# The passage from attention to feed: tile 0 transposed a round earlier, its wide products dealt out singly, VectorE's work reordered

## What was changed

On TensorE the transpose of tile 0 moves from `turn` into the round of the last scores; `routed_up` is split into `w1_up` and `w3_up`, which stand apart in `turn` for tiles 0 and 1; the last rounds' transposes of exponentials wait for the copy of x3t as well. On VectorE and GpSimd the merged passage is replaced by a `turn` written out, in which the statistics of tile 0 come a round earlier, its normalisation stands ahead of the last scores' addition, and its logits, comparisons and gates come ahead of other work. ScalarE copies tile 0 in the last scores' round. The feed behind the passage keeps its order.

```diff
 # GpSimd
-            merged(cross, 7, attend, MERGE + 2, 2, gate, FEED - 1, 2)
+            def turn():
+                inverse_root(0)
+                attend(TILES - 1, TILES - 1, lambda k: TILES - 1 - k < TILES)
+                inverse_root(1)
+                attend(TILES, TILES, lambda k: TILES - k < TILES)
+                attend(TILES + 1, TILES + 1, lambda k: TILES + 1 - k < TILES)
+
+            merged(cross, 7, attend, MERGE + 2, -1)
+            turn()
+            for i in range(2, TILES + 2):
+                if i < TILES:
+                    inverse_root(i)
+                gate(i - 2)
 # ScalarE, attend (behind the copy of the values) and turn
+                if is_step(i, TILES - 1):
+                    keep_normal(0)
...
-                keep_normal(0)
+                keep_normal(1)
                 attend(TILES + 1, TILES + 1, lambda k: TILES + 1 - k < TILES)
                 activate(0)
                 keep_context(TILES - 3)
-                keep_normal(1)
 # VectorE, attend and turn (statistics, moments, variance, normal, logits, compared, ahead,
 # ranked, sided, gated, shared_hidden, routed_hidden are the parts of the feed before)
                 if on(4):
                     normalise(i - 4)
+                if is_step(i, TILES - 1):
+                    normal(0)
...
                 if on(6):
                     residual(i - 6)
+                if is_step(i, TILES - 2):
+                    statistics(0)
+                    moments(0)
+                    variance(0)
+            def turn():
+                attend(TILES - 1, TILES - 1, lambda k: TILES - 1 - k < TILES)
+                statistics(1)
+                moments(1)
+                variance(1)
+                attend(TILES, TILES, lambda k: TILES - k < TILES)
+                normal(1)
+                logits(0)
+                compared(0)
+                ahead(0)
+                attend(TILES + 1, TILES + 1, lambda k: TILES + 1 - k < TILES)
+                ranked(0)
+                sided(0)
+                statistics(2)
+                moments(2)
+                variance(2)
+                normalise(TILES - 2)
+                gated(0)
+                normalise(TILES - 1)
+                residual(TILES - 4)
+                normal(2)
+                logits(1)
+                shared_hidden(0)
+                routed_hidden(0)
+                compared(1)
+                residual(TILES - 3)
+                ahead(1)
+                statistics(3)
+                ranked(1)
+                moments(3)
+                sided(1)
+                variance(3)
+                gated(1)
-            merged(cross, 9, attend, MERGE + 2, 2, feed, FEED - 1, 5)
+            merged(cross, 9, attend, MERGE + 2, -1)
+            turn()
+            for i in range(TURN, TILES + 5):
+                feed(i)
 # TensorE, weights_turned, attend and turn
+                if t >= TILES - 3:
+                    pe.wait_ge(x3t_done, 1 if t < TILES - 1 else 2)
...
                 if on(0):
                     scores(j)
+                if is_step(j, TILES - 1):
+                    pe.wait_ge(et_done, TILES - 3)
+                    normal_turned(0)
                 if on(5):
                     context_turned(j - 5, j - 6 if on(7) else 0)
...
-                pe.wait_ge(et_done, TILES - 1)
-                normal_turned(0)
-                context_turned(TILES - 4, TILES - 5)
                 pe.wait_ge(late_weights_in, 16)
                 pe.wait_ge(sc_done, TILES)
                 shared_up(0)
+                context_turned(TILES - 5, TILES - 6)
+                weights_turned(TILES - 2)
+                projected(TILES - 6, TILES - 4)
+                w1_up(0)
+                summed(TILES - 3)
+                pe.wait_ge(et_done, TILES - 1)
+                normal_turned(1)
+                w3_up(0)
+                context_turned(TILES - 4, TILES - 5)
                 weights_turned(TILES - 1)
                 projected(TILES - 5, TILES - 3)
                 summed(TILES - 2)
-                routed_up(0)
-                pe.wait_ge(et_done, TILES)
-                normal_turned(1)
                 summed(TILES - 1)
                 context_turned(TILES - 3, TILES - 4)
                 pe.wait_ge(cn_done, TILES)
                 shared_up(1)
                 projected(TILES - 4, TILES - 2)
-                routed_up(1)
+                w1_up(1)
+                pe.wait_ge(et_done, TILES)
+                w3_up(1)
...
-            merged(cross, POS_AT, attend, MERGE, 1)
+            merged(cross, POS_AT, attend, MERGE, 0)
```

More of the change, by code:

```diff
@@ L480, in attend, with inverse_root, gate @@
                                        mx[:, slot, :].unsqueeze(2).broadcast_to([P, HEADS, S]), ALU.subtract).then_inc(z_done, 1)
[L482 to L490, removed]
-            merged(cross, 7, attend, MERGE + 2, 2, gate, FEED - 1, 2)
+            def inverse_root(t):
+                k = t % 2
+                pool.wait_ge(ve3_done, t + 1)
+                pool.tensor_tensor(rs3[:, k:k + 1], ve3[:, k:k + 1], half[:], ALU.pow).then_inc(rs3_done, 1)
+            def gate(t):
+                k = t % 2
+                pool.wait_ge(sg_done, t + 1)
+                pool.wait_ge(gates_done, t + 1)
+                pool.tensor_tensor(sgg[:, k, :].rearrange("p (e n) -> p e n", e=EXPERTS), sg[:, k, 0:FR].rearrange("p (e n) -> p e n", e=EXPERTS),
+                                   gates[:, k, :].unsqueeze(2).broadcast_to([P, EXPERTS, HID]), ALU.mult).then_inc(sgg_done, 1)
+            def turn():
[10 more added lines that the diff above has]
+                gate(i - 2)
         @block.scalar
@@ L807, in attend, with tail_out, normal @@
                     residual(i - 6)
-            def feed(i, slot, on):
-                other = (slot + 1) % 2
-                L = lg[:, slot, :]
+                if is_step(i, TILES - 2):
+                    statistics(0)
+                    moments(0)
+                    variance(0)
+            def tail_out(t):
+                dve.wait_ge(f_ps, t + 1)
+                dve.tensor_tensor(at(x_all, t), bank[5][:, 0:D], at(x_all, t), ALU.add).then_inc(x_out, 1)
+            def normal(t):
+                k = t % 2
+                if t >= 2:
+                    dve.wait_ge(x3t_ps, t - 1)
+                dve.wait_ge(rs3_done, t + 1)
+                dve.tensor_scalar(x3[:, k, :], at(x_all, t), mv3[:, k, 0:1], rs3[:, k:k + 1], ALU.subtract, ALU.mult).then_inc(x3_done, 1)
@@ new lines, in statistics, with moments, variance @@
+            def statistics(t):
+                dve.wait_ge(x_att, t + 1)
+                dve.bn_stats(st3[:, t % 2, :], at(x_all, t)).then_inc(st3_done, 1)
+            def moments(t):
+                dve.wait_ge(st3_done, t + 1)
+                dve.nop(nofuse=True)
+                dve.bn_aggr(mv3[:, t % 2, :], st3[:, t % 2, :]).then_inc(mv3_done, 1)
+            def variance(t):
+                if t >= 2:
+                    dve.wait_ge(rs3_done, t - 1)
+                dve.wait_ge(mv3_done, t + 1)
+                dve.tensor_scalar(ve3[:, t % 2:t % 2 + 1], mv3[:, t % 2, 1:2], 1.0, EPS, ALU.mult, ALU.add).then_inc(ve3_done, 1)
@@ new lines, in logits, with shared_hidden, compared @@
+            def logits(t):
+                dve.wait_ge(shared_ps, t + 1)
+                dve.tensor_tensor(lg[:, t % 2, :], bank[2 + 2 * (t % 2)][:, 0:EXPERTS], ROW("rb"), ALU.add).then_inc(lg_done, 1)
+            def shared_hidden(t):
+                if t >= 2:
+                    dve.wait_ge(ht_ps, t - 1)
+                dve.wait_ge(sg_done, t + 1)
+                dve.tensor_tensor(hh[:, t % 2, FR:FF], bank[2 + 2 * (t % 2)][:, EXPERTS + FS:SW], sg[:, t % 2, FR:FF], ALU.mult)
+            def compared(t):
+                k = t % 2
+                L = lg[:, k, :]
@@ L812, in feed @@
                 mine = L.unsqueeze(2).broadcast_to([P, EXPERTS, EXPERTS])
                 theirs = L.unsqueeze(1).broadcast_to([P, EXPERTS, EXPERTS])
[L814 to L817, removed]
-                    residual(TILES - 2)
[L819 to L842, removed]
@@ L843, in feed @@
-                if is_step(i, 4):
-                    residual(TILES - 1)
[L845 to L885, removed]
@@ L886, in feed @@
-                if is_step(i, 2):
-                    residual(TILES - 4)
-            merged(cross, 9, attend, MERGE + 2, 2, feed, FEED - 1, 5)
+                dve.wait_ge(lg_done, t + 1)
+                dve.nop(nofuse=True)
+                dve.max(m8[:, k, :], L).then_inc(m8_done, 1)
+                dve.tensor_tensor(cmp_eq[:, k], theirs, mine, ALU.is_equal).then_inc(eq_done, 1)
+                dve.wait_ge(m8_done, t + 1)
+                dve.tensor_tensor(dz[:, k:k + 1], m8[:, k, 0:1], m8[:, k, 1:2], ALU.subtract).then_inc(dz_done, 1)
@@ new lines, in compared, with routed_hidden @@
+                dve.tensor_tensor(cmp_gt[:, k], theirs, mine, ALU.is_gt).then_inc(gt_done, 1)
```

(67 more changed lines are left out.)

## The program it belongs to

```python
x = x + xattn(layernorm(x), ctx, ctx, mask)      # scores not softmaxed; output normalised
x = x + attn(layernorm(x))                       # 16 heads of 8, relative positions, softmax
x = x + ffn(layernorm(x))                        # x: 128 x 32 x 128

def ffn(x):
    logits = xf @ router_w + router_b            # 8 experts
    topk_vals, topk_idx = top_k(logits, 2)
    gates = softmax(sparse)                      # -inf outside of the two
    routed = [silu(xf @ w1[e]) * (xf @ w3[e]) @ w2[e] for e in range(8)]
    shared = [silu(xf @ s1[e]) * (xf @ s3[e]) @ s2[e] for e in range(2)]
    return sum(gates[e] * routed[e]) + sum(shared)
```

## Baseline

| what | value |
|---|---|
| time, median of 3 (range) | 455.01 us (453.96 to 455.9) |
| profiled execution: its time, its span | 454.47 us, 452.7 us |
| TensorE busy | 423.4 us, 94% of the span |
| VectorE busy | 350.8 us, 77% |
| GpSimd busy | 244.8 us, 54% |
| ScalarE busy | 218.4 us, 48% |
| granted TensorE clock, mean | 0.985 of full speed |
| chain that ended last | PE 86%, DVE 5%, issue 3%, ACT 2%, DMA 2%, POOL 1% |

### Profiler output for the unedited kernel

How to read it: one execution, slowest core, us unless ns; L and a number is a source line. 1 busy time by engine, 2 the same in 40 slices (tenths; PEclk the granted TensorE clock), 3 DMA queues, 4 the chain that set the end, 5 groups by cost and what they waited for, 6 DMA issues and landing times.

```text
span 452.7 us, 18919 instructions
## 1 busy us (share of the span) xinstructions
PE 423.4 (94%) x7202; PEld 332.9 (74%) x7202; DVE 350.8 (77%) x1457; ACT 218.4 (48%) x613; POOL 244.8 (54%) x465
## 2 busy tenths in 40 slices
PE   6999999999999999998779898888899999999996
PEld 6888999988888888886445566655577777667774
DVE  6788788876786677766556578877799999999994
ACT  1113444444544454444467677767444444444442
POOL 6656666666555655564466577776244333444331
PEclk9999999999999999999789999999999999999999
DMA  4886333344444579443155564300000000000000
GB/s 145 262 233 189 100 100 100 97 133 129 127 146 148 137 188 264 152 121 73 48 166 171 147 172 129 98 4 4 0 20 18 13 20 17 20 19 15 17 17 25
DMA packets 50409, 45.09 MB, mean 100 GB/s; under 512 B 3792, under 2 KB 42384, under 8 KB 50192
## 3 DMA queue, kind: packets, MB, share of 16 engines
q1 hardware_dynamic: 49920, 43.79, 33.6%
q10 hardware_dynamic: 400, 0.10, 0.1%
HBM read 31.19 MB, written 10.58 MB: 92 GB/s over the span
## 4 chain that ended last, share of the span: by engine, by line
PE 86%; DVE 5%; issue 3%; ACT 2%; DMA 2%; POOL 1%; SPq 0%; ACTq 0%; DVEq 0%
PE psum L1123 8%; PE psum L985 6%; PE psum L1107 6%; PE psum L1108 6%; PE psum L914 6%; PE psum L915 6%; PE psum L1016 4%; PE psum L1035 4%; PE psum L1057 4%; PE psum L1115 4%; PE psum L1102 3%; PE psum L981 3%; PE psum L1065 3%; PE psum L996 3%; PE psum L965 3%
## 5 line engine op out<-in xcount | busy, mean ns | idle before, releaser
L485 POOL TENSOR_TENSOR arena<-arena,half 128x1 f32<-128x1 f32 x32 | 17.5, 548 | 76.5 <-DVE arena L875 76.5
L914 PE MATMUL psum<-arena 128*128 128x129 f32 x256 | 49.8, 276 | 0.3 <-DMA arena<-piece_scratch 0.3
L915 PE MATMUL psum<-arena 128*128 128x129 f32 x256 | 49.5, 274 | 0.0
L757 DVE SCALAR_TENSOR_TENSOR arena<-row_sb,arena,psum 128x128 f32<-128x128 f32 x128 | 36.8, 381 | 15.5 <-PE psum L985 15.5
L479 POOL TENSOR_TENSOR arena<-arena 128x512 f32<-128x512 f32 x32 | 33.5, 1047 | 26.0 <-POOL v_blk L320 12.3
L431 POOL TENSOR_TENSOR arena<-arena,half 128x1 f32<-128x1 f32 x32 | 17.5, 548 | 50.6 <-DVE arena L716 50.6
L508 ACT ACTIVATE pos_st<-psum 128x512 f32<-128x512 f32 x32 | 19.1, 597 | 52.7 <-PE psum L1016 52.6
L1123 PE MATMUL psum<-w_sb,arena 128*128 128x128 f32 x320 | 41.2, 275 | 2.0 <-ACT arena L588 1.7
L1123 PEld LDWEIGHTS psum<-w_sb,arena 128*128 128x128 f32 x320 | 38.4, 192 | 4.6 <-ACT arena L588 2.2
L914 PEld LDWEIGHTS psum<-arena 128*128 128x128 f32 x256 | 40.4, 198 | 0.5 <-DMA arena<-piece_scratch 0.5
L915 PEld LDWEIGHTS psum<-arena 128*128 128x128 f32 x256 | 38.7, 191 | 0.0
(11 more groups left out here) (149 smaller groups left out, 1223.4 us busy)
## 6 DMA issues: line engine op xcount, KB each, us to landing
arena<-in_ctx_main SPq DMA_DIRECT2D x32, 512.0 KB
pos_scratch<-pos_st SPq DMA_DIRECT2D x32, 256.0 KB, 3.1
pos_sb<-pos_scratch SPq DMA_DIRECT2D x64, 128.0 KB, 2.9
k_blk<-k_all SPq DMA_DIRECT2D x64, 32.0 KB
out_x<-x_all SPq DMA_DIRECT2D x32, 64.0 KB, 1.5
pos_sb<-in_mask SPq DMA_DIRECT2D x1, 1028.0 KB, 5.0
arena<-piece_scratch SPq DMA_DIRECT2D x64, 9.1 KB
w_sb<-in_weights SPq DMA_DIRECT2D x1, 964.0 KB, 7.6
```

The lines of the kernel that those rows point to most:

```text
L757: dve.scalar_tensor_tensor(t_sb[:, slot, b, :], ROW("xbv"), g_sb[:, slot, b, D:GW], t_bank[:, b * D:(b + 1) * D], ALU.mult, ALU.add).then_ ...
L914: mm(o, c_sb[:, slot, b, 0, 0:D], c_sb[:, slot, b, 0, :], start=n == 0, stop=False)
L915: mm(o, c_sb[:, slot, b, 1, 0:D], c_sb[:, slot, b, 1, :], start=False, stop=False)
```

## Timing with the edit

New time over old: 1.0069, so slower.

| what | before | after |
|---|---|---|
| median (range) | 454.45 us (453.22 to 455.9, 6 executions) | 458.39 us (453.52 to 461.4, 6 executions) |
| ratio, 95% interval | | 1.0069 (1.0035 to 1.0102) |
| profiled execution: its time, its span | 454.47 us, 452.7 us | 453.52 us, 451.7 us |
| mean granted clock, profiled execution | 0.985 | 0.985 |
| mean granted clock, the other executions after | | 0.967 to 0.978 |

A forecast was written before the change was run, and what follows sets the result against it. TensorE was taken to set the pace in the feed, so only gaps in the passage ahead could go: 455.0 - 1.3 of removable waits + 0.8 of new wait = 454.5 us, with a range of 452.6 to 456.3 us.

The forecast's parts named there:

- only the passage could change: Ahead of the feed, TensorE is busy 8.30 of 10 us between 310 and 320; only gaps there can go.
- the feed would keep its pace: In the feed stage, TensorE is busy 10.00 of 10 us between 330 and 340 us and its order of work stays.
- 1.3 us of waits as removable: Before the feed: first products' two waits for the transposed tile's copy, 1.0 us, and tile 0's transpose for VectorE, 0.3.
- the new wait ahead of the last scores' addition: Last scores' round: tile 0 is normalised first, the addition comes some 0.6 us later, TensorE's new wait is about 1.3 us.
- partly made good, because later waits on VectorE shrink: After the last scores: of the new wait of about 1.3 us, 0.8 us stays on the path.
- bring the last context's normalisation back to about the same time: On VectorE: filled without gaps from 309.3 us, it starts the last context normalisation at about 318.25, as before.
- The strongest way to a slower end: Last scores' round: new wait goes through whole while VectorE's extra work holds the last sums; about 456.3 us.

## Afterwards

### Why the prediction was wrong

It forecast 454.5 us, with 452.6 to 456.3, and the kernel took 458.4. The main cause has two parts. VectorE's and GpSimd's new order is enough to make the passage from the last scores to the first w2 product some 1.8 us longer at full clock (18.43 us before, 20.20 after; 20.10 and a median of 457.2 us, against 455.0 before, with that order alone and TensorE's and ScalarE's as before). And behind the waits that TensorE then had, the granted clock fell to 0.50, from 2.4 to 1.2 GHz, in one of the two traced executions of the change: the passage took 24.38 us there. The others weren't traced, but with idle products put into these waits, and nothing else changed, the median went from 459.64 to 455.9 us.

- The forecast said that only the passage could change and that the feed would keep its pace. That held: TensorE is busy 10.00 of 10 us from 330 to 340 us before and after, and from the first w2 product to the end the two traces take 125.7 and 125.6 us.
- It counted 1.3 us of waits as removable: those of the first shared products for the copy of the transposed tile (1.0 us) and of tile 0's transpose (0.3 us). They went, and 0.4 us of another with them. This term was right.
- It saw the new wait ahead of the last scores' addition: GpSimd's subtraction, then the inverse root, then VectorE's normalisation of tile 0. The trace shows that chain: subtraction from 305.24 us, root from 306.24, normalisation from 306.83. TensorE waited 0.9 us for the tile and 0.4 for its copy, the 1.3 us that were forecast.
- **The step that failed** is that this wait would be "partly made good, because later waits on VectorE shrink", with 0.8 us on the path: VectorE, filled without gaps, was to bring the last context's normalisation back to about the same time. It came 1.9 us later: it began 9.67 us behind the start of the last scores before the change and 11.59 us after. VectorE had nearly the same work in that stretch (busy 7.54 us before, 7.77 after), but not without gaps: it waited 2.5 us there for projections of a TensorE that was late itself, against 1.4 us before. Later waits on VectorE grew: 1.6 us at the last sums and 0.5 us at the next shared product, for two context normalisations that stand behind tile 0's ranks and tile 2's statistics. So 2.1 us of later waits came on top of the 1.3 us instead of making part of them good; new waits of 3.4 us stand against 1.7 us removed. With the first of those normalisations moved ahead of the ranks, the wait at the last sums fell from 1.6 to 0.8 us and the next one grew from 0.5 to 1.1: the passage kept 20.04 us and the median 458.73.
- **What was left out** is the clock. The sum has no term for it: every product counts as long as before, when the clock was 1.00 throughout the passage. In the longer traced execution of the change TensorE stood still for up to 1.6 us at a time (busy 0.01 and 0.00 of single microseconds), and behind two such waits the clock was about 0.50 in three and in six windows of one microsecond, where the w1 product's pair took 1.91 us for 1.02. The Trainium skill, on the page "TensorE: Matmul & The Clock Gate", section "Part 1: The HAM clock gate (the "warmup" mystery)", says that "the default state is throttled, and activity releases the throttle". The trace agrees with the second half: TensorE was busy 1.00 of each microsecond from 310 to 313 us, and the clock was back at 1.00 from 313 us.
- The strongest way to a slower end was named, and it is the one that came about: a new wait that goes through whole while VectorE holds the last sums. It was priced at 456.3 us, with a chance of 0.11 for any end over 0.5% slower. The price is about that of the passage at full clock: with idle products in the waits the kernel took 455.9 us, 1.4 us more than before on that chip. The clock's share came on top.

Not settled: how much of the median each fall takes (idle products at the first wait alone gave 459.18 us, at the last sums alone 457.83, with overlapping intervals); and which part of VectorE's order costs most, tile 0's normalisation ahead of the last scores' addition or tile 0's logits and gates ahead of the last context normalisations, since the two weren't run apart. TensorE's new order wasn't run with VectorE's old one. Nor is it shown that TensorE's new order costs anything of its own: with VectorE's order alone the ratio to before is 1.0062, with the whole change 1.0069 and 1.0106, and the intervals overlap.

### What to carry to other kernels

Work of the next stage that is put ahead on a well filled engine pays only if what the current stage waits for isn't behind it: follow the products between the two engines in both directions before filling an engine "without gaps". In a passage where TensorE is short of work, read the granted clock of several executions, not of one: a wait can cost its own length and then that of the slow clock behind it. Here waits of 1.2 and 1.6 us stood in a passage that took 24.38 us, for 20.20 at full clock. A trace of the fastest execution hides that, and the time from one fixed instruction to another shows what the span doesn't: the passage began anywhere from 305.91 to 308.70 us in the traces.

### What the runs showed of the hardware

The clock fell behind single TensorE waits of 1.2 and 1.6 us, and in one trace (idle products at the last sums alone) behind one of 0.6 us that followed a gap of 1.0 us; but not always: with waits of 0.9 and 1.6 us, in the first trace after the change, it stayed at 1.00, and so it did with two of 1.2 us, where VectorE's and GpSimd's order was changed alone. In the three traces in which it fell in the passage it had done so behind the wait for tile 0, the wait at the last sums, or both, and the passage took 21.12, 21.87 and 24.38 us for 20.20. Idle products between the real ones, 1.16 and 0.61 us of them at the first wait, 1.60 and 0.39 at the last sums, left the length of the passage as it was (20.19 us), so they cost nothing there.
